# An embedding kernel with eleven instead of seven features looked up on TensorE

## The chip, the cores and the metric

The kernel runs on one core of one Trainium2 chip. Times are microseconds on the device. The kernel before takes 423.02 us, the median of three runs (421.53 to 423.67). The profiled execution, from which all rows below come, took 423.88 us; the profile's span, from the first to the last instruction, is 422.1 us.

## What is computed

2048 samples, 26 features, vectors of 128 values. For each sample the 26 rows are fetched from 26 tables, all products of two of its 27 vectors (26 rows and the dense one) are formed, and three layers follow:

```python
e = stack([tbl_f[ids[:, f]] for f in range(26)], axis=1)       # 2048 x 26 x 128
sd = einsum('bfd,bd->bf', e, dense)                            # 26
ss = einsum('bfd,bgd->bfg', e, e);  pairs = ss[:, iu, ju]      # 325, upper triangle
z = concatenate([dense, sd, pairs], axis=1)
h = concatenate([z, dense], axis=1)                            # 607
h = maximum(h @ W_top1 + b_top1, 0)                            # 512
h = maximum(h @ W_top2 + b_top2, 0)                            # 256
y = h @ W_top3                                                 # 1
```

Sixteen of the tables have fewer than 1300 rows; twelve of them have exactly 1000 rows. The others have 12500 or 125000.

## The kernel before

The samples are taken in eight chunks of 256 (NCHUNK, CHUNK), each in two halves of 128 (Q). The vectors of a chunk stand in vec (128 values on the partitions, sample by sample, V = 27 vectors each), in two buffers.

Two ways lead into vec. SMALL = 7 of the tables with 1000 rows are kept in SBUF, split into table_hi and table_lo, and looked up on TensorE: VectorE compares the ids (wanted, the same on all partitions) with each partition's row numbers and writes one-hot columns (onehots, L542: 256 columns an instruction, eight instructions a feature in two halves of the buffer onehot), and TensorE multiplies them with the table (look_up, L619: eight times hi and lo). The other 19 features (GATHERED, G) are gathered by GpSimd, one indirect DMA for 128 rows of one feature (L262), into rows, and transposed by TensorE in five groups of up to four (transposes, L638). The dense vector is transposed with the last group. Both go through two PSUM banks psT; ScalarE copies each fill into vec (copy_pair, copy_transposes, L405), and t_full and t_copied count the fills. A group of rows may be gathered anew once it has been transposed (L256).

The products of a half chunk are 128 small matmuls, 27 x 26 each, four in the four strips of the array (batch_products, L652); they are taken in four batches of 32 into psG. ScalarE copies the odd batches and VectorE the even ones to gram (copy_products, L405 and L514). SP stores a chunk's products to DRAM in four DMAs (through_dram, L348), waits for them, and loads back what is needed, with pairs on the partitions, in six (L369). The first layer multiplies the dense vector, read out of vec at a stride (w1d, L678), and three tiles of pairs (w1p, L684); the second layer works on high and low parts of its input and weights, three products (L703), for which VectorE makes the low part (lower, L565); the third is L709.

TensorE's order is written out by hand. In step m, four slots for each half chunk, it looks up features of chunk m + 1, transposes groups of the half chunk that follows, does a quarter of the MLP of chunk m - 1 in the second half's slots, and a batch of products. The first chunk's look-ups come ahead of all steps, while the tables are loaded, split by ScalarE (hi) and VectorE (lo), and kept. In the last step the products of the last chunk go through DRAM by halves, and the rest of the MLP follows.

SP's queue holds the ids, the dense rows, the wanted ids of a chunk in two DMAs (L294, 512 and 384 KB), the stores and the loads, in one written order with waits between.

Of the kernel before, what the change touches and what calls it, by code (L numbers as in the profile page):

```python
# [4 lines left out]
FEATURES = 26  # L5
SMALL_ROWS = 1000
SMALL = 7
# [27 lines left out]
def dlrm_tower(nc: bass.Bass, dense, ids, small_ids, tables, w_pairs, w_top1, b_top1, w_top2, b_top2, w_top3, out):  # L35
# [6 lines left out]

    fp32, fp32r, i32 = mybir.dt.float32, mybir.dt.float32r, mybir.dt.int32
    ALU = mybir.AluOpType
# [12 lines left out]
    Q = CHUNK // P  # L68
    S = 4

    E = 1
    STRIPS = S // E
    STRIP = P // STRIPS
    USED = (STRIPS - 1) * STRIP + E * V
    GROUPS = CHUNK // S
    SUBGROUPS = P // S
    BATCH = 8
# [3 lines left out]
    HALF = KS // 2  # L83
# [7 lines left out]
    NT = len(TGROUPS)  # L91
    NPAIRS = (SMALL + 1) // 2
    FIRST_SMALLS = SMALL - SMALL // 2

    QUARTERS = [[0], [1], [2], list(range(3, NT))]

    T_PLACE, PAIR_PLACE, HALF_FILLS = [], [], 0
    for h, ts in enumerate(QUARTERS):
        if h % 2 == 1:
            PAIR_PLACE.append(HALF_FILLS)  # L100
            HALF_FILLS += 1
        for t in ts:
            T_PLACE.append(HALF_FILLS)
            HALF_FILLS += 1
    MLP_FILLS = 4

    START_T = [[t for t in (2 * pair, 2 * pair + 1) if t < NT] for pair in range(NPAIRS)]
    START_PAIR = [pair + sum(len(ts) for ts in START_T[:pair]) for pair in range(NPAIRS)]

    def t_fill(m, q, t):  # L110

        if isinstance(m, int) and m == 0 and q == 0:
            return START_PAIR[t // 2] + 1 + t % 2
        alone = isinstance(m, int) and m == NCHUNK - 1 and q == 1
        return NPAIRS + NT + HALF_FILLS * (Q * m + q - 1) + (t if alone else T_PLACE[t])

    def looked_up(q, h):

        i = BATCHES * q + h
        return i if SMALL == Q * BATCHES or i < SMALL - 1 else {Q * BATCHES - 1: SMALL - 1}.get(i)  # L120

    def small_fill(m, pair):

        if isinstance(m, int) and m == 0:
            return START_PAIR[pair]
        return NPAIRS + NT + HALF_FILLS * (Q * (m - 1) + pair // 2) + PAIR_PLACE[pair % 2]

    def standing(m, u):

        return m if isinstance(m, int) else 2 + u  # L130

    def late(m, q):


        return isinstance(m, int) and m == NCHUNK - 2 and q == 1

    def following(m, u, q):

        if q + 1 < Q:
            return m, u, q + 1  # L140
        return None if isinstance(m, int) and m == NCHUNK - 1 else (m + 1, 1 - u, 0)

# [4 lines left out]
    with ctx:  # L147
# [9 lines left out]
        SLOTS = 2 * Q  # L157
# [652 lines left out]
```

## Time and profile before

| | |
|---|---|
| median of three runs | 423.02 us |
| profiled execution | 423.88 us |
| its span | 422.1 us |
| busy: PE, PEld, DVE, ACT, POOL | 334.8, 284.4, 178.6, 165.6, 292.1 us |
| granted TensorE clock, mean | 0.923 |
| moved by DMA | 43.39 MB |

PE is TensorE's matmuls, PEld its weight loads, DVE VectorE, ACT ScalarE, POOL GpSimd, SP the queue of most DMAs. The busy time of PE is modelled, and matmuls overlap: a matmul's row shows some 0.28 us where the next one starts 0.12 us later. The distance of starts is what a matmul costs in a row of them. The granted clock is 1.00 at 2.4 GHz and 0.50 at 1.2 GHz; a value between is a stretch with both. An fp32 matmul stands as two rows.

### The profile page before, as it was taken

Reading aid. Unit: us, or ns where it says so; the run is one execution under the profiler, and the core shown is the slowest. Engines: PE = TensorE matmul, PEld = TensorE weight load, DVE = VectorE, ACT = ScalarE, POOL = GpSimd, SP = SyncE. Lnnn points to the kernel's source line nnn. Section 1 sums busy time; section 2 is a strip of 40 time slices with the busy share of each in tenths; the row PEclk is TensorE's granted clock in tenths of the full one; section 3 lists DMA queues with packets and bytes.
Section 4 is the critical chain, followed back from the end, with each engine's and each line's share of the span. In section 5 each row is a group of like instructions: output and inputs, shape, how many; then the busy total and the mean of one; then the engine's idle time right before and its main releaser. Section 6 shows DMA issues by size and latency. Waiting matters only on the chain.

```text
span 422.1 us, 13650 instructions
## 1 busy us (share of the span) xinstructions
PE 334.8 (79%) x5824; PEld 284.4 (67%) x5824; DVE 178.6 (42%) x508; ACT 165.6 (39%) x226; POOL 292.1 (69%) x312
## 2 busy tenths in 40 slices
PE   0477588873999858997599688998899859868797
PEld 0366587762787746886488586888688747646685
DVE  1669665563235631366215273356335712310101
ACT  1265244641345431445133344454445423443112
POOL 6777777777777777777777777777777777774000
PEclk9989798998899968999789899999999969997699
DMA  5996544357223443254423635245724431343200
GB/s 89 244 232 176 150 103 112 91 139 131 61 57 100 123 109 92 55 120 130 113 58 64 141 107 107 57 97 129 138 55 102 126 90 55 81 133 74 54 17 0
DMA packets 53611, 43.39 MB, mean 103 GB/s; under 512 B 34312, under 2 KB 47207, under 8 KB 53554
## 3 DMA queue, kind: packets, MB, share of 16 engines
q1 hardware_dynamic: 43810, 22.59, 25.9%
q0 software_dynamic: 9728, 19.94, 16.7%
q8 instruction: 47, 0.77, 0.8%
q14 instruction: 10, 0.08, 0.1%
q10 hardware_dynamic: 16, 0.01, 0.0%
HBM read 36.76 MB, written 5.76 MB: 101 GB/s over the span
## 4 chain that ended last, share of the span: by engine, by line
POOL 57%; issue 21%; PE 12%; DMA 6%; ACT 1%; DVE 1%; POOLq 1%
POOL rows L262 57%; DMA rows<-in_tbl,index 5%; PE psM L684 3%; PE psT L619 2%; PE psM L703 1%; PE psM L678 1%; PE psG L684 1%; PE psG L652 1%; PE psT L638 1%; PE psG L678 1%; ACT vec L405 1%; DVE onehot L542 1%; PE psM L709 0%; DMA index<-in_ids 0%; POOLq L256 0%
## 5 line engine op out<-in xcount | busy, mean ns | idle before, releaser
L262 POOL DMA_INDIRECT rows<-in_tbl,index x304 | 291.1, 957 | 93.4 <-issue 90.9
L405 ACT ACTIVATE vec<-psT 128x256 f32<-128x256 f32 (+2 forms) x144 | 123.0, 974 | 151.0 <-PE psT L638 87.4
L542 DVE TENSOR_SCALAR onehot<-wanted,row_of 125x256 fp32r<-125x256 int32 x448 | 140.5, 383 | 93.9 <-PE psT L619 85.1
L619 PE MATMUL psT<-onehot,table_hi 125*128 125x256 f32 x448 | 125.5, 313 | 40.4 <-DVE table_lo L520 16.0
L619 PEld LDWEIGHTS psT<-onehot,table_hi 125*128 125x128 f32 x448 | 93.0, 208 | 45.2 <-issue 30.9
L619 PE MATMUL psT<-onehot,table_lo 125*128 125x256 f32 x448 | 119.0, 299 | 0.0
L619 PEld LDWEIGHTS psT<-onehot,table_lo 125*128 125x128 f32 x448 | 93.5, 209 | 0.5 <-issue 0.5
L638 PE MATMUL psT<-ident,rows 128*128 128x128 f32 x320 | 53.7, 295 | 39.1 <-DMA rows<-in_tbl,index 28.9
L638 PEld LDWEIGHTS psT<-ident,rows 128*128 128x128 f32 x320 | 38.6, 149 | 45.2 <-DMA rows<-in_tbl,index 19.8
L652 PEld LDWEIGHTS psG<-vec 128*27 128x27 f32 x4096 | 46.4, 109 | 18.3 <-issue 12.5
L652 PE MATMUL psG<-vec 128*27 128x26 f32 x4096 | 55.4, 196 | 2.9 <-ACT vec L405 1.9
L565 DVE SCALAR_TENSOR_TENSOR hid_lo<-psM,hid_hi 128x512 fp32r<-128x512 f32 x14 | 9.7, 692 | 95.5 <-ACT hid_hi L431 56.0
L684 PEld LDWEIGHTS psM<-pairs,w1p 118*128 118x128 f32 (+1 forms) x168 | 36.2, 216 | 17.4 <-issue 12.6
L684 PE MATMUL psM<-pairs,w1p 118*128 118x256 f32 (+1 forms) x168 | 46.4, 416 | 0.0
L678 PE MATMUL psM<-vec,w1d 128*128 128x256 f32 x56 | 30.9, 642 | 1.5 <-issue 1.5
L514 DVE COPY gram<-psG 123x208 f32<-123x208 f32 x32 | 16.9, 528 | 28.3 <-PE psG L652 25.3
L431 ACT ACTIVATE hid_hi<-psM 128x512 fp32r<-128x512 f32 x14 | 8.4, 598 | 50.4 <-PE psM L684 50.4
L405 ACT ACTIVATE gram<-psG 123x208 f32<-123x208 f32 x32 | 17.9, 559 | 7.7 <-PE psG L652 7.1
L405 ACT ACTIVATE table_hi<-gram 125x1024 fp32r<-125x1024 f32 x7 | 7.5, 1068 | 20.4 <-DMA gram<-in_tbl 20.4
L703 PE MATMUL psM<-hid_hi,w_hi 128*128 128x256 f32 x64 | 13.5, 292 | 0.0
L678 PEld LDWEIGHTS psM<-vec,w1d 128*128 128x128 f32 x56 | 11.1, 218 | 2.6 <-issue 1.3
L703 PE MATMUL psM<-hid_lo,w_hi 128*128 128x256 f32 x64 | 12.8, 281 | 0.0
(30 smaller groups left out, 105.4 us busy)
## 6 DMA issues: line engine op xcount, KB each, us to landing
products<-gram SPq DMA_DIRECT2D x28, 175.5 KB
rows<-in_tbl,index POOLq DMA_INDIRECT x304
wanted<-in_small_ids SPq DMA_DIRECT2D x8, 512.0 KB, 8.9
gram<-in_tbl SPq DMA_DIRECT2D x7, 448.0 KB
wanted<-in_small_ids SPq DMA_DIRECT2D x8, 384.0 KB
pairs<-products SPq DMA_DIRECT2D x21, 104.0 KB
rows<-in_r_dense_features SPq DMA_DIRECT2D x16, 64.0 KB
gram<-in_W_top SPq DMA_DIRECT2D x4, 256.0 KB
```

The source lines that it names most:

```text
L262: pool.indirect_dma_start(out=rows[q][:, v * D:(v + 1) * D], out_offset=None, in_=tables[GATHERED[v]], in_offset=bass.IndirectOffsetOnAxis ...
L405: return act.activation(o, i, ACT.Copy)
L431: act.activation(hid1_hi[:, 2 * h:2 * h + 2, :], layer1(m, h)[:, :, :], ACT.Relu).then_inc(mlp_copied, 1)
L514: return dve.tensor_copy(o, i)
L542: last = dve.tensor_scalar(onehot[:, half, k, :], wanted[0:KP, i, :], row_of[0:KP, o:o + 1], None, ALU.is_equal)
L565: dve.scalar_tensor_tensor(hid1_lo[:, 2 * h:2 * h + 2, :], layer1(m, h)[:, :, :], 0.0, hid1_hi[:, 2 * h:2 * h + 2, :].bitcast(fp32), ALU.m ...
L619: last = pe.matmul(psT[bank][:, i % 2 * CHUNK:(i % 2 + 1) * CHUNK], part[:, i, o * D:(o + 1) * D], onehot[:, half, k, :], start=o == 0 and ...
L638: last = pe.transpose(psT[bank][:, v % 4 * P:(v % 4 + 1) * P], rows[q][:, v * D:(v + 1) * D], ident[:, :])
L652: last = pe.matmul(psG[h % 2][strip * STRIP:strip * STRIP + E * V, h // 2 % 2, g * E * W:(g + 1) * E * W], mine, mine.rearrange("d (s v) - ...
L678: pe.matmul(to, w1d[:, j * P:(j + 1) * P], vec[u][:, :].rearrange("d (n s v) -> d s n v", s=S, v=V)[:, :, groups, G], start=True, stop=False)
L684: last = pe.matmul(to, w1p[0:end, t, j * P:(j + 1) * P], mine[0:end, t, samples], start=False, stop=t == KT - 1)
L703: last = pe.matmul(psM[0][:, j, :], w[:, i, j * P:(j + 1) * P], x[:, i, :], start=i == 0 and w is w2_hi and x is hid1_hi, stop=i == J1 - 1 ...
```

## The change

SMALL becomes 11, so 15 features are gathered (four transposed groups for each half chunk) and eleven looked up, in six pairs, the last with one feature. One comparison covers both features of a pair (512 columns); the buffer onehot holds two quarters of a pair (KC = 2 row numbers each), in place of two halves of a feature. The wanted ids are loaded by pairs into three slots; a slot is loaded again when VectorE has written the pair in it. The fills of psT go round four banks, psG has one bank for each of two batches of 64 matmuls, and psM stays. Of the two batches ScalarE copies the first and VectorE the second, the latter between two quarters of a pair. The dense vector is copied out once more, packed, into dense_t for the first layer. The second layer is taken in fp32 with w2 as it is, without the split of hid1. The tables are staged in six places of vec in place of four in gram. TensorE's order, SP's order and the last step are rewritten.

```diff
-SMALL = 7
+SMALL = 11
...
-    BATCH = 8
+    BATCH = 16
...
+    KC = 2
+    CS = KS // KC
...
+    PAIR_OF = [{0: 0, 1: 1, 2: 2, 3: 3}, {0: 4, 2: 5}]
...
+    BANKS = 4
...
+    WANTED_SLOTS = 3
...
-        onehot = sb("onehot", [KP, 2, HALF, CHUNK], fp32r)
+        onehot = sb("onehot", [KP, 2, KC, 2, CHUNK], fp32r)
...
+            def replace_wanted(m, pair):
+                sp.wait_ge(onehot_ready, CS * (NPAIRS * m + pair + 1))
...
+                load_wanted(m + (pair + WANTED_SLOTS) // NPAIRS, (pair + WANTED_SLOTS) % NPAIRS)
...
+            def step(m, u):
...
+                else:
+                    store_products(m - 1, 1 - u, None)
+                refill(m, u, 0)
+                replace_wanted(m + 1, 0)
+                if not first:
+                    load_pairs(m - 1, None)
+                for pair in (1, 2):
+                    replace_wanted(m + 1, pair)
...
+            def last_step(m, u):
+                store_products(m - 1, 1 - u, None)
+                load_pairs(m - 1, None)
+                for q in range(Q):
+                    store_products(m, u, q)
+                    load_pairs(m, q)
...
         def _(act):
+                if G in vs:
+                    copy(dense_t[u][:, :, q * SUBGROUPS:(q + 1) * SUBGROUPS],
+                         bank[:, (len(vs) - 1) * P:len(vs) * P].rearrange("d (n s) -> d s n", s=S))
...
         def _(dve):
+            def onehots(m, pair, parts):
...
+                for c in parts:
+                    if c == 0:
+                        dve.wait_ge(wanted_ready[slot], 16 * (NPAIRS // WANTED_SLOTS * m + pair // WANTED_SLOTS + 1))
...
+                    for k in range(KC):
+                        o = c * KC + k
+                        last = dve.tensor_scalar(onehot[:, c % 2, k, 0:n, :], wanted[0:KP, slot, 0:n, :],
+                                                 row_of[0:KP, o:o + 1], None, ALU.is_equal)
                     last.then_inc(onehot_ready, 1)
...
+            for pair in range(NPAIRS):
+                onehots(0, pair, range(0, 2))
+                for i in range(2 * pair, min(2 * pair + 2, SMALL)):
+                    split(i)
+                onehots(0, pair, range(2, CS))
...
+            def step(m, u):
+                for pair in range(NPAIRS):
+                    onehots(m + 1, pair, range(0, 2))
+                    if pair == 0 and not (isinstance(m, int) and m == 0):
+                        batch(m - 1, 1 - u, 1)
+                    if pair == 4:
+                        batch(m, u, 0)
+                    onehots(m + 1, pair, range(2, CS))
...
         def _(pe):
+            def look_up(m, u, pair):
...
+                for c in range(CS):
+                    pe.wait_ge(onehot_ready, CS * (NPAIRS * m + pair) + c + 1)
+                    for f in range(n):
+                        for k in range(KC):
+                            o = c * KC + k
+                            for part in (table_hi, table_lo):
...
+                    last.then_inc(t_full if c == CS - 1 else onehot_used, 1)
...
-                        pe.matmul(to, w1d[:, j * P:(j + 1) * P],
-                                  vec[u][:, :].rearrange("d (n s v) -> d s n v", s=S, v=V)[:, :, groups, G],
-                                  start=True, stop=False)
+                        pe.matmul(to, w1d[:, j * P:(j + 1) * P], dense_t[u][:, :, groups], start=True, stop=False)
...
-                            for w, x in ((w2_hi, hid1_hi), (w2_lo, hid1_hi), (w2_hi, hid1_lo)):
...
+                            last = pe.matmul(psM[0][:, j, :], w2[:, t, j * P:(j + 1) * P], hid1[:, t, :],
+                                             start=t == 0, stop=t == J1 - 1)
...
+            def step(m, u):
                 for q in range(Q):
+                    for h in range(SLOTS):
+                        if h in PAIR_OF[q]:
+                            look_up(m + 1, 1 - u, PAIR_OF[q][h])
+                        transposes(*following(m, u, q), h)
+                        if q == 1 and not first:
                             mlp(m - 1, 1 - u, h)
+                        if h % 2 == 1:
+                            products_of(m, u, q, h // 2)
...
+            def last_step(m, u):
+                for g in range(BATCHES):
+                    products_of(m, u, 0, g)
+                for t in range(NT):
+                    transposes(m, u, 1, t)
+                for g in range(BATCHES):
+                    products_of(m, u, 1, g)
+                for h in range(MLP_FILLS):
+                    mlp(m - 1, 1 - u, h)
+                for q in range(Q):
+                    for h in range(2):
+                        mlp(m, u, h, q)
                 for h in range(2, MLP_FILLS):
                     mlp(m, u, h)
```

## Rows read from the trace of the kernel before

**Rows 1.** The page's first part: busy time, share of the span, instructions.

```profile
PE 334.8 (79%) x5824; PEld 284.4 (67%) x5824; DVE 178.6 (42%) x508; ACT 165.6 (39%) x226; POOL 292.1 (69%) x312
```

**Rows 2.** The page's fourth part: the chain that ended last, by engine.

```profile
POOL 57%; issue 21%; PE 12%; DMA 6%; ACT 1%; DVE 1%; POOLq 1%
```

**Rows 3.** The page's fifth part: group xcount | busy, mean ns | idle before, releaser.

```profile
L262 POOL DMA_INDIRECT rows<-in_tbl,index x304 | 291.1, 957 | 93.4 <-issue 90.9
```

**Rows 4.** Waits, TensorE for gathers: us in total, times, longest.

```profile
PE psT L638 <- DMA rows<-in_tbl,index: 28.9, 9, 7.1
```

**Rows 5.** By step: stretch, us, busy (PE PEld DVE ACT POOL), clock, DMA, GB/s.

```profile
49.30:82.10 32.80, 29.46 (x664) 26.73 (x664) 21.09 (x64) 15.86 (x21) 24.87 (x27) 0.87 0.46 113
...
281.00:323.20 42.20, 38.81 (x726) 32.58 (x725) 20.70 (x62) 19.57 (x28) 31.96 (x34) 1.00 0.48 107
323.20:376.60 53.40, 44.52 (x924) 36.90 (x924) 18.74 (x55) 22.63 (x32) 40.29 (x44) 0.94 0.35 95
```

**Rows 6.** Timeline, TensorE: a look-up's first matmul, transposes, products (start, us).

```profile
281.00 0.38 PE L619 MATMUL psT<-onehot,table_hi 125*128 125x256 f32 x1
...
282.98 0.60 PE L638 MATMUL psT<-ident,rows 128*128 128x128 f32 x4
283.51 1.39 PE L652 MATMUL psG<-vec 128*27 128x26 f32 x64
```

**Rows 7.** Timeline, TensorE, start phase: two look-ups in a row, then transposes.

```profile
36.37 0.38 PE L619 MATMUL psT<-onehot,table_hi 125*128 125x256 f32 x1 [0.32 <-ACT vec L405]
...
39.00 0.36 PE L619 MATMUL psT<-onehot,table_hi 125*128 125x256 f32 x1 [0.48 <-DVE onehot L542]
...
41.21 0.60 PE L638 MATMUL psT<-ident,rows 128*128 128x128 f32 x4
```

**Rows 8.** VectorE by line: duration ns min/median/max, first and last start, forms.

```profile
L542 DVE TENSOR_SCALAR onehot<-wanted,row_of x448: 316/343/595, 11.5 to 365.7; 125x256 fp32r<-125x256 int32 x150
...
L565 DVE SCALAR_TENSOR_TENSOR hid_lo<-psM,hid_hi x14: 691/692/692, 116.3 to 402.2; 128x512 fp32r<-128x512 f32 x14
```

**Rows 9.** Timeline, TensorE, waits for ScalarE's copies: first and last of four.

```profile
289.37 0.38 PE L619 MATMUL psT<-onehot,table_hi 125*128 125x256 f32 x1 [0.88 <-ACT vec L405]
...
320.93 0.66 PE L638 MATMUL psT<-ident,rows 128*128 128x128 f32 x4 [0.34 <-ACT vec L405]
```

**Rows 10.** Timeline, TensorE: the first layer, half of its first quarter.

```profile
300.80 1.09 PE L678 MATMUL psM<-vec,w1d 128*128 128x256 f32 x2
301.71 1.48 PE L684 MATMUL psM<-pairs,w1p 118*128 118x256 f32 x6
303.03 1.10 PE L678 MATMUL psM<-vec,w1d 128*128 128x256 f32 x2
```

**Rows 11.** Timeline, TensorE, last step: a half chunk's products in one go.

```profile
391.14 3.03 PE L652 MATMUL psG<-vec 128*27 128x26 f32 x256 [1.88 <-ACT vec L405]
```

**Rows 12.** Timeline, SP: stores and loads near the end; landing of wanted ids.

```profile
365.17 4.28 SPq L348 DMA_DIRECT2D products<-gram  x4
373.53 3.75 SPq L369 DMA_DIRECT2D pairs<-products  x6
383.54 3.56 SPq L348 DMA_DIRECT2D products<-gram  x4
389.74 3.73 SPq L369 DMA_DIRECT2D rows<-products  x6
...
DMA to landing us min/median/max: 8.2/8.9/10.2
```

**Rows 13.** Timeline, TensorE: the last half chunk's first layer begins.

```profile
409.82 0.71 PE L678 MATMUL psG<-vec,w1d 128*128 128x128 f32 x2
```

**Rows 14.** Timelines, start: a split; the first step's look-up and transposes.

```profile
17.99 1.23 DVE L520 TENSOR_TENSOR table_lo<-gram,table_hi 125x1024 fp32r<-125x1024 f32 x1 [2.07 <-ACT table_hi L405]
...
49.28 0.55 PE L619 MATMUL psT<-onehot,table_hi 125*128 125x256 f32 x1 [4.16 <-DVE onehot L542]
...
52.84 1.05 PE L638 MATMUL psT<-ident,rows 128*128 128x128 f32 x4
```

More of the change, by code:

```diff
@@ L265, in gather @@
                             ).then_inc(rows_ready[q][t], 16)
-            def step(m, u, first, last):
+            def step(m, u):
                 for q in range(Q):
@@ L461, in step, with batch @@
[L461 to L470 removed]
+            def batch(m, u, q):
+                act.wait_ge(gram_full, BATCHES * (Q * m + q) + 1)
+                if q == 0 and not (isinstance(m, int) and m < 2):
+                    act.wait_ge(gram_stored, 16 * STORES * (m - 1))
+                at = q * SUBGROUPS
+                copy(gram[u][0:USED, :, at:at + BATCH].rearrange("a b n -> a n b"),
+                     psG[0][0:USED, 0:BATCH * W].rearrange("a (n b) -> a n b", n=BATCH)).then_inc(gram_copied[0], 1)
@@ L471, in step @@
+            def step(m, u):
+                first = isinstance(m, int) and m == 0
+                for q in range(Q):
+                    for h in range(SLOTS):
+                        if h in PAIR_OF[q]:
+                            copy_pair(m + 1, 1 - u, PAIR_OF[q][h])
+                        copy_transposes(*following(m, u, q), h)
+                        if q == 1 and not first:
                             mlp(m - 1, h)
-                        if h % 2 == 1 and not late(m, q):
-                            batch(m, u, q, h)
+                        if h == 1:
+                            batch(m, u, q)
@@ L535, in onehots @@
                             dve.wait_ge(onehot_used, used)
-                        elif i == 0:
+                        elif pair == 0:
                             dve.wait_ge(t_full, small_fill(m - 1, NPAIRS - 1) + 1)
                         else:
-                            dve.wait_ge(t_full, small_fill(m, i // 2 - 1) + 1)
-                    for k in range(HALF):
-                        o = half * HALF + k
-                        last = dve.tensor_scalar(onehot[:, half, k, :], wanted[0:KP, i, :], row_of[0:KP, o:o + 1], None,
-                                                 ALU.is_equal)
+                            dve.wait_ge(t_full, small_fill(m, pair - 1) + 1)
@@ L759, in _ @@
             for pair in range(NPAIRS):
-                for i in range(2 * pair, min(2 * pair + 2, SMALL)):
-                    look_up(0, 0, i)
-                for t in START_T[pair]:
-                    transposes(0, 0, 0, t)
+                if pair < NT:
+                    transposes(0, 0, 0, pair)
+                look_up(0, 0, pair)
             over_chunks(pe, step, last_step)
```

471 lines of the change are left out of this document (172 added, 299 removed).

## The prediction

> **What bounds the kernel now.** I read the page's busy shares first: TensorE 79%, GpSimd 69%, VectorE 42%, ScalarE 39% [rows 1]; the busiest engine by that list is not the one that bounds. The chain that ended last says which does: over half of it is GpSimd's gathers, and a fifth is "issue", time in which an engine waits for nothing that is seen [rows 2]. Both belong to one group: 304 gathers of 957 ns with 0.30 us of issue before each (90.9 us over 304) [rows 3], so 1.26 us for one and some 382 us for all of them, nearly the whole span. TensorE gets its rows late: its transposes wait 28.9 us, in nine places, for a gather's data [rows 4]. The table by step shows it too: the step from 281.0 to 323.2, for which GpSimd had run ahead, took 42.2 us with TensorE at the full clock, and the step after it, with 15% more TensorE work, 53.4 [rows 5]. The six steps from 82.1 to 376.6 average 49.1 us [rows 5]. So there are two clocks in this kernel: GpSimd's 38 gathers in a step, 47.9 us, and TensorE's own work, 42.2.
>
> **Gathers and TensorE, per step.** With 15 gathered features for 128 samples instead of 19, GpSimd needs 30 x 1.26 = 37.8 us in a step. This is below TensorE's 42.2 of before, so the step is from now on what TensorE's order takes, and I work it out from that 42.2 us step.
>
> Look-ups. One feature is 16 matmuls and takes 1.98 us to the next instruction [rows 6]; seven are 13.9. Afterwards a pair is 32 matmuls in four quarters, of which only two are written ahead; the third can be written only when the first is consumed. The trace has this pattern once, in the start phase, where two features follow each other: 36.37 to 41.21, 4.84 us, with a stop of 0.5 us for VectorE's next half [rows 7]. What it becomes hangs on the new VectorE instruction, 512 columns wide, which the trace does not show. Bounds: 0.34 us (what 256 columns take now) and 0.69 (512 columns from PSUM) [rows 8]. From 512 to 1024 columns an instruction of one element per step grows by 1.04 ns a column, 692 to about 1226 [rows 8, 14], leaving 158 ns fixed; 256 columns would be 425 ns by that line, but the comparisons take 343 [rows 8]. So they run on a steeper-than-one rate, and I add half a column's time: 343 + 133 = 0.48 us. With 1.04 ns a column it would be 0.61.
>
> The Trainium skill, VectorE: DVE Perf Modes, section "Mode 2×_2P — use both read ports for one tensor", says that a one-source instruction with source and destination in SBUF handles two fp32 elements a cycle. The 343 ns row leans to it; by that rule the sum is the one below, and at one element a cycle it is the third rival's.
>
> A quarter of two such instructions, 0.42 us apart, lasts 0.9 us. TensorE consumes the first quarter by 1.2 us (0.22 to the second matmul, six of 0.1175, 0.28 for the last), the third is there at 2.25 against 2.1 without a wait, and the fourth is in time: a pair takes 4.2 us. The eleventh feature alone, with half quarters, takes 2.6 (two short waits). Per step 5 x 4.2 + 2.6 = 23.6, rounded lead-ins 0.2: 23.8 against 13.9, **+9.9**. Bounds 21.8 (no waits: eleven of 1.98) and 26.4 (0.61 us: a pair takes 4.7).
>
> Transposes. Two groups of four fewer, 0.53 us each with the step to the next [rows 6]: **-1.0**.
>
> First layer. The four matmuls with w1d read the dense vector at a stride from vec and take 0.91 us each time, while three others of 256 columns take 1.32, so 0.44 each [rows 10]. From the packed dense_t they should cost 0.44: **-1.9**. Its two extra copies of 128 columns a step are ScalarE's, which was busy for 19.6 of the 42.2 us [rows 5].
>
> Second layer. 24 short matmuls at the look-ups' pace of 0.1175 us with their lead are 3.0 [rows 6]; eight fp32 ones of 0.44 take 3.6: **+0.6**. VectorE's two splits of 0.69 us go with it [rows 8], and the cover for mlp 3 goes: it now comes 0.5 us behind its predecessor's last matmul with only a transpose group between, while ScalarE's two activations need about 1.2: **+0.7**.
>
> PSUM. Four waits for ScalarE's copy, 0.34 to 0.88 us, stand in that step, 2.9 together [rows 9]. With four banks in place of two, every fill waits for the one four back: **-2.9**. Next late are the quarters, counted above.
>
> Products. The same 256 matmuls, in four batches and not eight. The eight took 7.2 us in that step, the slowest 1.3; half a step's in one go took 3.03 [rows 11]. I take 6.8, **-0.4**, bounds 5.8 and 7.6. The copies grow to 416 columns, one in two on VectorE as before; they sit between the second and third quarter of pairs 0 and 4, where VectorE waits for TensorE anyway. If that cover failed it would be 0.8 us, twice a step.
>
> Sum: 42.2 + 9.9 - 1.0 - 1.9 + 0.6 + 0.7 - 2.9 - 0.4 = **47.2 us a step**. Against the 49.1 of before that is a gain of 1.9 only. The step in which no first chunk is behind (no MLP, 3 x 3.5 + 0.95 + 0.7 = 12.2 less) takes 35.0, where before 32.8 [rows 5].
>
> Moved on SP's queue: the ids of a pair are asked for when the pair three before it is written, 256 KB each. In a step SP first issues four stores (4.3 us [rows 12]), dense and index, then the ids of pair 3, at about 8 us; 384 or 512 KB land after 8.2 to 10.2 us [rows 12], half of that after an estimated 5 to 7, so at 13 to 15; the pair's first quarter is due at 15. I take nothing, with up to 2 us a step as the upper bound. The load of pairs stands ahead of pair 4's ids and is as close.
>
> **Start.** Before, the second table's split ended at 19.2, and the first step's look-ups began at 49.3 [rows 14]. Now the first look-up is of a pair and needs two tables; 256 KB fewer ids stand ahead of them, half a table's bytes and an estimated 1.6 us, so it begins at 17.6. From then on a pair's period is a chain: TensorE consumes the fourth quarter, VectorE writes the next pair's second (0.9) and splits two tables (2 x 1.14 to 1.23), and only then TensorE goes on. At the full clock 4.4 + 0.9 + 2.4 = 7.7 us; at 1.2 GHz, as the look-up at 49.3 ran after TensorE had waited 4.16 us (3.56 us for its sixteen matmuls, in a step with a granted clock of 0.87 [rows 5, 14]), 7.1 + 0.9 + 2.4 = 10.4. TensorE now idles some 2.9 us in each period. I take the middle, 9.05: five periods are 45.3, and 3.8 for the single feature and w1d: the first step begins at **66.7**, against 49.3. Bounds 60 and 74.
>
> **Tail.** From the last step's begin it is SP's row of round trips: VectorE's copy 0.9, stores 4.3, landing 4.1, loads 3.75, then twice 3.5 + 2.6 + 3.7 for the half chunks [rows 12]: 32.7, landing 2.9, and from the last half's first layer to the end 12.3 now [rows 13], 11.9 after. **47.5 us** against 45.5 (376.6 to 422.1 [rows 5]); the sixth chunk's MLP, 13 us, fits before it.
>
> **Total.** 66.7 + 35.0 + 6 x 47.2 + 47.5 = 432.4 us of span; the profiled execution lay 1.8 above its span (423.88 to 422.1), so **434 us**. That execution is 0.9 above the median of the three runs, within their spread.
>
> **Rivals.**
> 1. TensorE waits for no quarter: VectorE's 512 columns in 0.37 us or less. The look-ups then cost 21.8, 1.9 less in each of seven steps, and 0.3 in each of five start periods: 434 - 15 = 419, faster. For it: VectorE was busy for only 20.7 of the 42.2 us [rows 5]. Against it: a third quarter cannot be begun before the first is consumed, and no wide VectorE row is that short. It decides from 1.5 us a step on.
> 2. The start and the steps as worked out: 434.
> 3. VectorE's instruction at one element per step, 0.61 us: a pair 4.7, the step 2.6 longer, the start 4: 434 + 22 = 456. For it the 692 ns row; against it the 343.
> 4. The ids come late: 2 us in each of seven steps, 448. For it SP's four stores ahead; against it that only the part beyond the deadline costs.
> 5. The change doesn't free TensorE from the gathers: their data comes as late as before, the step stays at 49.1, 447. Against it GpSimd's 37.8 us are 9 less than TensorE's step.
>
> **How the numbers follow.** About 0.5% (2 us) is what a measurement can tell from no change. Chances: forecast 0.55, of which 0.05 would end faster and 0.09 the same, by a start near 60 and a step near 46; rival 1 0.18 (0.02 of it the same); rival 3 0.12; rival 4 0.12; rival 5 0.03. So faster 0.21, same 0.11, slower 0.68. The range: the start -7 to +7, six steps of -1 to +1.5, and into rival 1 and rival 4 and 3: 416 to 454.
>
> **What would show it.** GpSimd no longer in the chain, idle before gathers; the pair's 32 matmuls in about 4.2 us with one short wait for onehot; that instruction at 0.48 us; w1d's matmuls at the time of w1p's; the first step's look-ups at 60 to 74 us; steps near 47. A step below 46 or a start below 60 would make it wrong to the fast side; a VectorE instruction over 0.55 us, or waits for wanted, to the slow side.

## The result, and the profile after

The kernel after takes 444.73 us (median of four runs, 440.47 to 446.68), against 422.37 of the kernel before beside it: a ratio of 1.051, with a 95% interval of 1.043 to 1.060. It is slower, as forecast, by about twice what was forecast. The profiled execution took 445.24 us and its span is 443.4, where 432.4 was expected. Times of one kernel spread by up to 3%, and the traces below of the kernel with 4 of 15 gathers and of the one with the strided read are of executions over 1.5% above the fastest of their kernel.

From the page (busy time, chain by engine, and the gathers' group with the idle time before it), which answers to [rows 1 to 3]:

```profile
PE 374.2 (84%) x6208; PEld 334.2 (75%) x6208; DVE 193.9 (44%) x415; ACT 171.1 (39%) x197; POOL 247.3 (56%) x248
...
PE 74%; issue 11%; DVE 9%; ACT 3%; DMA 2%; POOL 1%; DVEq 0%
...
L236 POOL DMA_INDIRECT rows<-in_tbl,index x240 | 246.2, 1026 | 128.9 <-issue 69.0
```

The gathers are gone from the chain (57% before, 1% now), and TensorE holds three quarters of it. The waits by engine (us in total, times, longest) show the same from GpSimd's side, and answer to [rows 4]:

```profile
POOL rows L236 <- PE psT L604: 58.9, 27, 9.3
...
PE psG L622 <- issue: 16.2, 11, 3.0
...
PE psT L587 <- DVE onehot L521: 5.7, 23, 0.4
PE psM L663 <- ACT hid L430: 4.8, 8, 0.9
```

Now GpSimd waits for TensorE, 58.9 us; TensorE's waits for gathered rows inside the steps, 28.9 us before, are gone. What TensorE does wait for in its steps is, above all, "issue": nothing that the profile names, in the products' line (L622). By step (stretch, us, busy time of PE, PEld, DVE, ACT, POOL, clock, DMA share, GB/s), beside [rows 5]:

```profile
63.01:99.25 36.24, 35.08 (x721) 31.98 (x721) 22.44 (x51) 16.79 (x19) 23.61 (x24) 0.95 0.52 124
99.25:147.20 47.95, 45.05 (x780) 39.73 (x773) 22.50 (x50) 20.58 (x24) 36.98 (x37) 1.00 0.55 111
147.20:195.60 48.40, 44.68 (x774) 39.67 (x773) 21.71 (x50) 19.78 (x23) 31.13 (x32) 1.00 0.47 101
195.60:248.67 53.07, 44.83 (x777) 39.71 (x773) 23.07 (x51) 19.80 (x23) 31.19 (x32) 0.99 0.41 95
248.67:298.80 50.13, 46.82 (x772) 42.14 (x772) 21.52 (x49) 19.84 (x23) 28.85 (x29) 0.95 0.38 90
298.80:350.60 51.80, 45.96 (x777) 41.17 (x773) 22.35 (x50) 19.78 (x23) 29.84 (x31) 0.97 0.43 93
350.60:397.30 46.70, 44.76 (x870) 40.14 (x873) 21.33 (x47) 19.93 (x23) 17.09 (x17) 1.00 0.30 67
397.30:443.40 46.10, 33.86 (x588) 28.35 (x576) 2.27 (x4) 11.49 (x18) 0.00 (x0) 0.89 0.24 49
```

Each step begins with its first look-up, the last with its products. TensorE is busy for 44.7 to 46.8 us in each of the six steps from 99.25 to 397.30, and yet they last from 46.7 to 53.1, 49.7 on average: what differs between them is mostly idle time. Where it lies is read from TensorE's timeline; its rows answer to [rows 6, 9, 11] (start, us, the group, and in brackets the idle time before it and what ended it):

```profile
24.55 0.38 PE L587 MATMUL psT<-onehot,table_hi 125*128 125x256 f32 x1 [2.80 <-DVE table_lo L498]
33.63 0.35 PE L587 MATMUL psT<-onehot,table_hi 125*128 125x256 f32 x1 [3.08 <-issue]
...
109.04 1.48 PE L622 MATMUL psG<-vec 128*27 128x26 f32 x120
111.56 0.25 PE L622 MATMUL psG<-vec 128*27 128x26 f32 x8 [1.05 <-issue]
...
116.65 0.36 PE L587 MATMUL psT<-onehot,table_hi 125*128 125x256 f32 x1
120.91 0.60 PE L604 MATMUL psT<-ident,rows 128*128 128x128 f32 x4
121.44 1.55 PE L622 MATMUL psG<-vec 128*27 128x26 f32 x128
...
159.21 0.38 PE L622 MATMUL psG<-vec 128*27 128x26 f32 x26 [1.18 <-issue]
174.28 0.28 PE L587 MATMUL psT<-onehot,table_lo 125*128 125x256 f32 x1 [0.79 <-issue]
206.78 0.78 PE L622 MATMUL psG<-vec 128*27 128x26 f32 x55 [0.62 <-issue]
220.75 0.25 PE L622 MATMUL psG<-vec 128*27 128x26 f32 x6 [1.90 <-issue]
248.67 0.57 PE L587 MATMUL psT<-onehot,table_hi 125*128 125x256 f32 x1 [3.74 <-issue]
262.39 0.38 PE L622 MATMUL psG<-vec 128*27 128x26 f32 x26 [0.74 <-issue]
277.69 0.28 PE L587 MATMUL psT<-onehot,table_lo 125*128 125x256 f32 x1 [0.83 <-issue]
310.23 0.66 PE L622 MATMUL psG<-vec 128*27 128x26 f32 x55 [1.16 <-issue]
324.88 0.25 PE L622 MATMUL psG<-vec 128*27 128x26 f32 x6 [3.04 <-issue]
```

The first two rows are pairs of the start; the idle time of 33.63 there is not among the stops counted below. In the others two things are to be seen. A batch of 64 products stands as 128 rows (two for one fp32 matmul). The batch at 121.44 runs through; the one at 109.04 stops after 120 of 128 rows, with 8 left, and goes on 1.05 us later, though it needs nothing that it didn't need at its start. And the stops keep to their places in the program: 26, 55 and 6 rows from the end of a batch and inside one look-up, in the loop's first pass (159 to 221) and again in its second (262 to 325). With one more at 298.60 (0.15) they are 9.84 us in products and 1.62 in look-ups, and with the 3.74 at the border of the two passes 15.2 us in six steps.

### The profile page after: what moved, and what is told of

Read it like the earlier page. It is cut to its first block, busy times and chain, and to the rows that moved or that the text cites. A ratio compares the mean times of both kernels' runs of the same rounds, so it can differ in the third digit from the quotient of the medians.

```text
span 443.4 us, 14386 instructions
## 1 busy us (share of the span) xinstructions
PE 374.2 (84%) x6208; PEld 334.2 (75%) x6208; DVE 193.9 (44%) x415; ACT 171.1 (39%) x197; POOL 247.3 (56%) x248
## 4 chain that ended last, share of the span: by engine, by line
PE 74%; issue 11%; DVE 9%; ACT 3%; DMA 2%; POOL 1%; DVEq 0%
PE psT L587 36%; PE psG L622 11%; PE psM L651 8%; DVE onehot L521 7%; PE psM L658 6%; PE psT L604 5%; PE psM L647 3%; DMA rows<-in_tbl,index 2%; PE psM L663 2%; ACT vec L397 2%; DVE table_lo L498 1%; PE psG L651 1%; ACT hid L430 1%; POOL rows L236 1%; DVE gram L546 1%
## 5 line engine op out<-in xcount | busy, mean ns | idle before, releaser
L236 POOL DMA_INDIRECT rows<-in_tbl,index x240 | 246.2, 1026 | 128.9 <-issue 69.0
L521 DVE TENSOR_SCALAR onehot<-wanted,row_of 125x512 fp32r<-125x512 int32 (+1 forms) x384 | 166.1, 481 | 142.8 <-PE psT L587 130.3
L587 PE MATMUL psT<-onehot,table_hi 125*128 125x256 f32 x704 | 192.9, 309 | 25.2 <-issue 9.9
L397 ACT ACTIVATE vec<-psT 128x512 f32<-128x512 f32 x112 | 123.9, 1191 | 167.8 <-PE psT L587 164.1
L587 PE MATMUL psT<-onehot,table_lo 125*128 125x256 f32 x704 | 182.2, 293 | 1.6 <-issue 1.6
L587 PEld LDWEIGHTS psT<-onehot,table_hi 125*128 125x128 f32 x704 | 142.1, 202 | 39.5 <-issue 16.7
L587 PEld LDWEIGHTS psT<-onehot,table_lo 125*128 125x128 f32 x704 | 142.7, 203 | 0.0
L622 PE MATMUL psG<-vec 128*27 128x26 f32 x4096 | 53.8, 193 | 20.5 <-issue 16.2
L622 PEld LDWEIGHTS psG<-vec 128*27 128x27 f32 x4096 | 45.3, 104 | 32.1 <-issue 27.1
L604 PE MATMUL psT<-ident,rows 128*128 128x128 f32 x256 | 39.9, 284 | 14.9 <-DMA rows<-in_tbl,index 14.9
L604 PEld LDWEIGHTS psT<-ident,rows 128*128 128x128 f32 x256 | 31.7, 147 | 16.1 <-issue 14.9
L651 PE MATMUL psM<-pairs,w1p 118*128 118x256 f32 (+1 forms) x168 | 42.2, 388 | 0.0
L658 PE MATMUL psM<-hid,w 128*128 128x256 f32 x128 | 29.1, 381 | 0.0
L658 PEld LDWEIGHTS psM<-hid,w 128*128 128x128 f32 x128 | 23.6, 190 | 3.3 <-ACT hid L427 0.4
L397 ACT ACTIVATE gram<-psG 123x416 f32<-123x416 f32 x16 | 14.7, 921 | 19.4 <-PE psG L622 19.4
L647 PE MATMUL psM<-dense_t,w1d 128*128 128x256 f32 x56 | 17.3, 391 | 0.0
```

Of the source, the lines that this page charges most:

```text
L236: pool.indirect_dma_start(out=rows[q][:, v * D:(v + 1) * D], out_offset=None, in_=tables[GATHERED[v]], in_offset=bass.IndirectOffsetOnAxis ...
L397: return act.activation(o, i, ACT.Copy)
L521: last = dve.tensor_scalar(onehot[:, c % 2, k, 0:n, :], wanted[0:KP, slot, 0:n, :], row_of[0:KP, o:o + 1], None, ALU.is_equal)
L587: last = pe.matmul(psT[bank][:, f * CHUNK:(f + 1) * CHUNK], part[:, 2 * pair + f, o * D:(o + 1) * D], onehot[:, c % 2, k, f, :], start=f = ...
L604: last = pe.transpose(psT[bank][:, v % 4 * P:(v % 4 + 1) * P], rows[q][:, v * D:(v + 1) * D], ident[:, :])
L622: last = pe.matmul(psG[g][STRIP * s:STRIP * s + V, n * W:(n + 1) * W], vec[u][:, at:at + V], vec[u][:, at:at + W], start=True, stop=True)
```

## The experiments

Times are medians, and ratios stand against the kernel before, timed beside each. The kernel before took 422.37 to 423.89 us there, so a difference against the kernel after is good to some 2 us.

**The bound of before.** The kernel before, with four gathers fewer in each half chunk from the second chunk on (the four keep the first chunk's rows, so part of the gathering is left out):

```diff
-                        if v < G:
+                        if v < 15 or (v < G and isinstance(m, int) and m == 0):
                             pool.indirect_dma_start(
...
```

> The kernel before, with TensorE's work as it was, but from the second chunk on only 15 of its 19 features are gathered for each half chunk; the four others keep the first chunk's rows. This is the change's saving on GpSimd alone. If the gathers bound the kernel before, the steps fall from 49.1 us on average to the 42 of TensorE's own work and the waits for gathered rows at the end go: 422 - 40 = 380 to 388. If TensorE's own order was as near a bound, less than 15 us are gained: above 407.

390.89 us, ratio 0.928 (0.922 to 0.933): 31.5 us less: 3 us above the first expectation, and far below the second. The gathers were what bound the kernel before, as [rows 2, 3] say. No wait of TensorE for gathered rows is left in this trace, so 391 us is about what TensorE's work of before takes without them.

**The waits in the products.** First the kernel after with the same products issued 32 at a time, in each of the four slots, into the same two banks:

```diff
-                        if h % 2 == 1:
-                            products_of(m, u, q, h // 2)
+                        products_of(m, u, q, h // 2, (h % 2,))
...
```

> The changed kernel, but its batches of 64 products are issued 32 at a time, one half in each of the four slots, as long runs of products as before the change. Theory A: 64 products in a row (some 256 instructions in 1.7 us) run ahead of TensorE's supply of instructions, which is what the 9.8 us of waits in the middle of batches in steps 1 to 6 are. Then these waits fall to 2 us or less, the steps come down from 49.7 to some 48.2 us, and the time from 445 to 435 or 438. Theory B: the waits come from elsewhere (other transfers that hold up the fetch, the place in the loop), not from the length of a batch: the time stays within 2 us of 445, and waits of 1 to 3 us stand in the products or beside them as before.

432.04 us (430.17 to 433.95), ratio 1.021 (1.015 to 1.027): 12.7 us less than the kernel after. Its waits are now:

```profile
PE psG L622 <- issue: 9.7, 8, 2.4
...
PE psM L664 <- ACT hid L430: 1.9, 2, 0.9
```

6.1 of those 9.7 us stand in the last step, where the products still run in a row; in the six steps 9.84 us have become 2.83. The wait for hid has gone from 4.8 us to 1.9 as well, as there are now products between the second layer and the third, and TensorE's waits for onehot from 5.7 to 2.9. So of the 12.7 us some 7 are the stops in the batches of the six steps; the rest is mostly what the spread products cover.

Then the other way: all 128 products of a half chunk in a row, in the last slot (ScalarE's copy of the first batch moves with them).

```diff
-                        if h % 2 == 1:
-                            products_of(m, u, q, h // 2)
+                        if h == SLOTS - 1:
+                            for g in range(BATCHES):
+                                products_of(m, u, q, g)
...
```

> The kernel after, but all 128 products of a half chunk are issued in a row in the last slot, not 64 in each of two slots (ScalarE's copy of the first batch moves with them). Theory A: TensorE runs out of instructions in long runs of tiny matmuls, and the longer the run the more it waits; spreading them in 32s gave 12.7 us back, so joining them should cost about as much again, 2 us a step: 455 us, with waits of 1 to 3 us in the middle of the runs that end on nothing. Theory B: the waits in the batches of 64 come from something else that falls into them by chance (such as a transfer on the same memory): then one run of 128 has no more of them than two of 64, and the time stays at 442 to 447 us.

480.66 us (476.01 to 483.49), ratio 1.129 (1.120 to 1.137): 36 us more than the kernel after, where theory A expected 10. The waits:

```profile
PE psG L622 <- issue: 41.0, 20, 3.8
```

They have grown by 24.8 us, and TensorE's busy time from 374.2 to 386.8 us, with the granted clock at 0.908 on average in place of 0.954. The two together are 37.4 us, and the span grew by 36.7. So the direction is theory A's, and the size beyond it: the waits in the six steps' products grow faster than the length of the run, from 2.8 us (32) to 9.8 (64) and 30.0 (128).

A lower clock follows long stops in the kernel after as well. These stretches lie behind its two longest, which end at 248.67 and 324.88 (columns as in the table by step):

```profile
249.00:253.50 4.50, 4.50 (x22) 4.50 (x22) 1.76 (x4) 0.00 (x0) 0.00 (x0) 0.50 0.65 147
326.00:329.00 3.00, 3.00 (x16) 3.00 (x16) 1.72 (x5) 0.00 (x0) 0.00 (x0) 0.50 0.00 0
```

The granted clock of 0.50 is 1.2 GHz in place of 2.4: the pair at 248.67 takes 6.3 us and the one at 325.10 takes 5.4, where 4.2 to 4.5 is usual.

Last, whether other transfers cause it: the kernel after with 4 of 15 gathers from the second chunk on (the other rows keep the first chunk's values, so gathering is left out).

```diff
-                        if v < G:
+                        if v < G and (v % 4 == 0 or (isinstance(m, int) and m == 0)):
                             pool.indirect_dma_start(
...
```

> The kernel after, but from the second chunk on only one gather of each transposed group is made, 4 of 15 for a half chunk; the other rows keep the first chunk's values. It asks whether TensorE's waits in the middle of its product batches come from the transfers of the gathers (theory B) or from its own use of instructions (theory A). A: those waits stay, some 15 us of waits that end on nothing, and the time stays at 440 to 446 us, as the gathers are off the chain. B: they fall by more than half, and the time to 430 to 436 us.

438.97 us (433.58 to 440.47), ratio 1.034 (1.026 to 1.042), between the two expectations. TensorE's timeline shows the stops at the same places, with the same numbers of rows left (26, 55, 6, in both passes), but of other lengths:

```profile
161.47 0.38 PE L622 MATMUL psG<-vec 128*27 128x26 f32 x26 [0.59 <-issue]
...
207.52 0.66 PE L622 MATMUL psG<-vec 128*27 128x26 f32 x55 [1.01 <-issue]
220.76 0.25 PE L622 MATMUL psG<-vec 128*27 128x26 f32 x6 [1.52 <-issue]
...
310.14 0.66 PE L622 MATMUL psG<-vec 128*27 128x26 f32 x55 [0.29 <-issue]
```

Products' waits are 13.0 us in all, against 16.2, and 6.1 against 9.8 in the six steps, where the gathers were left out. Where TensorE stops is set by the program, not by the gathers' transfers. Whether these set a part of the length isn't shown: in the four runs below that make all gathers and leave the order of the batches of 64 alone, such waits in the six steps are 6.8 to 8.6 us, so 6.1 is not far outside of what other edits give.

**The third quarter.** The kernel after with the one-hot buffer in four parts of one row number each, in place of two of two, so that VectorE can be three parts ahead (same size):

```diff
-    KC = 2
+    KC = 1
...
-        onehot = sb("onehot", [KP, 2, KC, 2, CHUNK], fp32r)
+        onehot = sb("onehot", [KP, 4, KC, 2, CHUNK], fp32r)
...
```

> The changed kernel, but the buffer of one-hot columns, of the same size, is handled in four parts of one row number each in place of two parts of two, so that VectorE can refill a part while TensorE is in the next. If the quarters' hand-over costs TensorE 0.3 us a pair and 0.6 for the single feature, as the prediction had it, a pair goes from 4.3 to some 4.0 us, a step gets 1.9 to 2.1 us shorter, and the time falls by 13 us to 432. If the hand-over is hidden, or twice the semaphores cost as much, nothing changes: 443 to 447.

434.25 us (427.53 to 436.04), ratio 1.030 (1.025 to 1.034), 10.5 less. TensorE's waits for onehot inside matmuls, 5.7 us in 23 before the edit, are now:

```profile
PE psT L587 <- DVE onehot L521: 0.8, 2, 0.5
```

Most pairs take 3.82 to 3.88 us where they took 4.1 to 4.5. The waits for quarters are there in the kernel after, and without them some 10 us are gained; rival 1, by which TensorE waits for no quarter, put that at 15. Not all of it lies where rival 1 had it: the profiled execution is the fastest of the five, with a span of 425.7 us, and of the 17.7 us that this is shorter, 7.7 lie ahead of the first step, which begins at 55.32 in place of 63.01 (rival 1: 1.5), and nearly all of the rest in the seven steps (rival 1: 13.3).

**The start.** The kernel after, where VectorE, from the second pair on, splits a pair's two tables before it writes the pair's first two quarters rather than after:

```diff
-                onehots(0, pair, range(0, 2))
+                if pair == 0:
+                    onehots(0, pair, range(0, 2))
                 for i in range(2 * pair, min(2 * pair + 2, SMALL)):
                     split(i)
+                if pair != 0:
+                    onehots(0, pair, range(0, 2))
```

> The changed kernel, but in the start phase VectorE splits a pair's tables before it writes the pair's first two quarters, not after, from the second pair on. If the period of the start is a chain (the pair's last quarter consumed, one quarter written, two splits, next pair), the splits now lie beside TensorE's last two quarters: some 1.2 us less in each of five periods, the first step's look-ups begin near 57 us in place of 63, and the time is 439. If the start is paced by the tables' arrival, the look-ups begin at 63 as before: 445.

437.01 us (433.94 to 443.85), ratio 1.035 (1.030 to 1.040), 7.7 less. The timeline of the start, from the second pair's first matmul:

```profile
23.91 0.35 PE L590 MATMUL psT<-onehot,table_hi 125*128 125x256 f32 x1 [1.41 <-DVE onehot L521]
30.32 0.36 PE L590 MATMUL psT<-onehot,table_hi 125*128 125x256 f32 x1 [1.55 <-DVE onehot L521]
36.75 0.35 PE L590 MATMUL psT<-onehot,table_hi 125*128 125x256 f32 x1 [1.55 <-DVE onehot L521]
```

The period falls to 6.4 us, from 9.1 between the same two pairs of the kernel after (24.55 and 33.63 above): the chain of splits that the prediction named was there. That is 2.7 us less a period, not the 1.2 expected, and the first step begins at 52.32 us, where 57 was expected.

**The dense vector.** The kernel after, with the first layer reading the dense vector at a stride out of vec again:

```diff
-                        pe.matmul(to, w1d[:, j * P:(j + 1) * P], dense_t[u][:, :, groups], start=True, stop=False)
+                        pe.matmul(to, w1d[:, j * P:(j + 1) * P], vec[u][:, :].rearrange("d (n s v) -> d s n v", s=S, v=V)[:, :, groups, G], start=True, stop=False)
```

> The kernel after, but the first layer reads the dense vector out of vec at a stride again, as the kernel before did (the packed copy dense_t is still made, and not used). The prediction gave the packed read 1.9 us a step: four matmuls of 0.91 against 0.44 us, all in TensorE's own row. If that is right: 444.7 + 7 x 1.9 = 458 us, and the rows of those matmuls are about 0.9 us for two passes. Rival: the strided read only shows so long because of what stands before it in the queue, and nothing is lost: 443 to 447 us.

457.53 us (456.28 to 466.25), ratio 1.082 (1.077 to 1.087): 12.8 more than the kernel after, against 13.3 expected. The group of that line (busy time, mean ns of one row):

```profile
L647 PE MATMUL psM<-vec,w1d 128*128 128x256 f32 x56 | 30.8, 640 | 0.0
```

In the kernel after it is 391 ns (shown in the next section). The packed copy is worth about its term.

**VectorE's copies.** The kernel after, with ScalarE copying both batches:

```diff
-            def batch(m, u, q):
+            def batch(m, u, q, g):
...
-                act.wait_ge(gram_full, BATCHES * (Q * m + q) + 1)
+                act.wait_ge(gram_full, BATCHES * (Q * m + q) + g + 1)
...
```

> The kernel after, but ScalarE copies both batches of products of a half chunk, VectorE none. The prediction took VectorE's copies (0.9 us, between two quarters of a pair) to be covered, so no change: 443 to 447 us. Rival: they hold up the quarters that TensorE waits for, 0.8 us twice a step, and their removal gives 0.8 x 2 x 7 = 11 us: 434 us. A third way: ScalarE's queue, with 0.9 us more twice a step ahead of its copies of look-ups, becomes late: over 447, with TensorE's waits for vec grown by as much.

442.34 us (441.07 to 453.89), ratio 1.044 (1.037 to 1.051): no difference from the kernel after that these runs can tell. VectorE's copies, 898 ns each, were covered where they stood.

**All three edits at once.** Spread products, four parts, splits first (all as shown above; the split isn't repeated here):

```diff
-    KC = 2
+    KC = 1
...
-                        if h % 2 == 1:
-                            products_of(m, u, q, h // 2)
+                        products_of(m, u, q, h // 2, (h % 2,))
...
```

> The kernel after with three of the single edits at once: products issued 32 at a time in each slot, the one-hot buffer in four parts of a quarter's half, and at the start the tables split ahead of a pair's first columns. If the three terms are separate and add: 444.7 - 12.7 - 10.5 - 7.7 = 414 us, 2% under the kernel before. Rival: they share waits (one wait gone shows the next), and about two thirds is left: 424 us.

412.51 us (411.25 to 414.88), ratio 0.978 (0.972 to 0.984). By the medians the three terms add up (30.9 expected, 32.2 measured) and turn the change into a gain. Stage by stage not all of them do: the first step begins at 54.68 us, against 52.32 with the splits first alone and 55.32 with the four parts alone, so at the start these two give one gain and not two. What is next late then stands in the waits of this kernel:

```profile
DVE onehot L521 <- DMA wanted<-in_small_ids: 23.2, 10, 6.0
...
PE psT L590 <- DVE onehot L521: 12.9, 10, 3.3
```

VectorE waits for the ids of a pair: 23.2 us, against 7.6 in the kernel after, of which 6.0 and 5.8 are one wait at the very start. That is rival 4's mechanism, which in the kernel after was hidden under the rest. Its price is small as yet: of TensorE's 12.9 us of waits for VectorE, 9.1 stand at the start, up to the first matmul of the first step, and only 3.8 later.

**One feature instead of four.** The kernel before with eight features looked up and 18 gathered, nothing else:

```diff
-SMALL = 7
+SMALL = 8
...
-        hid2 = sb("hid2", [P, J2, CHUNK])
+        hid2 = gram[0][:, :, :, :].rearrange("p e v n -> p (e v n)")[:, 2 * KS * D:2 * KS * D + J2 * CHUNK].rearrange("p (t n) -> p t n", t=J2)
```

> The kernel before with one more feature looked up (8) and 18 instead of 19 gathered, nothing else of the change (hid2 moves into an unused part of a products buffer to make room). If the gathers are the bound of before, 36 x 1.26 = 45.4 us a step against 47.9: 7 x 2.5 = 17 us less, some 2 to 3 more at the start for the eighth table: 407 us; by the run with four gathers fewer, which gave 31.5 us, a quarter of that less the start: 417 us. Taken: 407 to 417. Rival: TensorE's step with one more look-up, 42.2 + 2 = 44.2, meets the gathers already and waits as often as before: 420 to 425.

413.48 us (411.4 to 419.91), ratio 0.974 (0.968 to 0.981). To this, the packed dense vector, as in the change:

```diff
+                if G in vs:
+                    copy(dense_t[u][:, :, q * SUBGROUPS:(q + 1) * SUBGROUPS],
+                         psT[t_fill(standing(m, u), q, t) % 2][:, (len(vs) - 1) * P:len(vs) * P].rearrange("d (n s) -> d s n", s=S))
...
-                                  vec[u][:, :].rearrange("d (n s v) -> d s n v", s=S, v=V)[:, :, groups, G],
+                                  dense_t[u][:, :, groups],
```

> The kernel before with eight features looked up, as in the run before this, and one more part of the change: the dense vector copied out once more, packed, for the first layer. With 18 gathers GpSimd ended its last gather 46 us ahead of the end, against 36 in the kernel before, so TensorE is now the later of the two by 10 us. The packed read took 13 us off the kernel after: here it should give those 10 and no more, as then the gathers bind again: 403 to 406 us. Rival: the two extra copies stand in ScalarE's queue ahead of the copies that TensorE waits for (29 us of waits for vec in that run), and eat it: 410 to 415 us.

403.70 us (402.12 to 407.63), ratio 0.958 (0.952 to 0.964). And to that, four banks for the fills, with two product batches in one bank:

```diff
-        psT = [pb(f"psT{i}", [P, 512]) for i in range(2)]
-        psG = [pb(f"psG{i}", [P, 2, 512]) for i in range(2)]
+        psT = [pb(f"psT{i}", [P, 512]) for i in range(4)]
+        psG = [pb(f"psG{i}", [P, 2, 256]) for i in range(2)]
```

> The run with eight look-ups and the packed dense vector, and four PSUM banks for the fills of look-ups and transposes in place of two, as in the change (each of the two product banks then holds two batches, and waits for the copy of the batch two before). The prediction gave the four banks 2.9 us a step, the waits for ScalarE's copy. If the gathers bind by then: no more than 1 to 3 us below the run with two banks, 402 to 405 us, and the waits for vec fall from some 29 us to under 5. Rival: the products' waits take their place: the time stays.

401.70 us (400.71 to 402.32), ratio 0.950 (0.945 to 0.954): 21 us under the kernel before, and the fastest here that makes every gather. TensorE's waits with two banks and with four:

```profile
PE psT L643 <- ACT vec L407: 19.3, 16, 6.2
...
PE psT L624 <- ACT vec L407: 14.2, 17, 1.3
...
PE psT L643 <- DMA rows<-in_tbl,index: 4.9, 2, 4.8
```

```profile
PE psT L643 <- DMA rows<-in_tbl,index: 19.6, 8, 5.7
...
PE psG L657 <- issue: 11.0, 11, 1.5
```

33.5 us of waits for ScalarE's copies went, and only 2 us of the time. Of what took their place, the waits for gathered rows are the largest part, 14.7 us more, and the products' waits for "issue" the next, 11.0 in place of 3.9, so the rival of this run holds in part too. The gathers and TensorE's order with eight look-ups come near each other here. The parts of the change that take work or waits off TensorE were worth having, and four more look-ups were too many in the order in which the change has them.

## Why the prediction was right or wrong

The direction and the reason for it held: the gathers stop binding, and TensorE's own order, with four more look-ups in it, is no shorter than the gathers were. The time, 434, was 10.7 us short, within its range. That it was no more is luck: the six steps took 14.9 us more than worked out, and the start and the tail 5.1 less. By its own terms:

| term | predicted, us | measured |
|---|---|---|
| start of the first step | 66.7 | 63.0 |
| step with no MLP | 35.0 | 36.2 |
| each of six steps | 47.2 | 49.7 |
| tail | 47.5 | 46.1 |
| span | 432.4 | 443.4 |

- **The step that failed: "Products. ... I take 6.8, -0.4, bounds 5.8 and 7.6".** In place of that, the products' stretches (from the first row of L622 to the next row of another line, summed over six steps, without the wait at the border of the two passes) are 52.9 us, 8.8 a step: 1.6 of it waits for "issue" in the middle of batches, and 7.2 without them, within the bounds. What failed is that stops were put at nothing. (The eight batches of the 42.2 us step, by the same reading, took 7.5 us, not 7.2.) The step took the price of a batch of 64 from rows of 32 and from one run of 256 rows that went through [rows 11]. That it did was luck: in each of the three kernels above with eight look-ups the same run stops once, for 1.5 to 2.1 us, and the two such runs in the last step of the kernel after stop three times, for 2.0 to 2.2 us. The two runs that spread and joined the products show the cost and its sign.
- Another 0.9 us a step is also "issue": 3.74 once at the border of two passes of the loop and 0.8 in each of two look-ups. The kernel before had the first of these as well, 4.04 us at 237.96; the prediction took its 42.2 us from a step without one. All waits for "issue" together are 2.5 us a step, as much as the whole miss (49.7 against 47.2).
- Look-ups: predicted 23.8 a step, measured 24.8, or 24.6 without the two waits inside them. Half a microsecond of that is the two pairs at 1.2 GHz behind the longest stops. The pair at 116.65 takes 4.26, predicted 4.2. VectorE's wide comparison takes 505 ns, predicted 480 (bounds 343 and 692), which rules out rival 3:

```profile
L521 DVE TENSOR_SCALAR onehot<-wanted,row_of 125x512 fp32r<-125x512 int32 x320 | 145.9, 505 | 73.9 <-PE psT L587 61.4 <-DMA wanted<-in_small_ids 7.6 <-issue 2.9
...
L521 DVE TENSOR_SCALAR onehot<-wanted,row_of 125x256 fp32r<-125x256 int32 x64 | 20.1, 365 | 68.9 <-PE psT L587 68.9
...
L647 PE MATMUL psM<-dense_t,w1d 128*128 128x256 f32 x56 | 17.3, 391 | 0.0
...
L546 DVE COPY gram<-psG 123x416 f32<-123x416 f32 x16 | 14.4, 898 | 74.6 <-PE psG L622 74.6
```

  (Groups by form; the row of L647 belongs to the point after this one.) 256 columns more cost 140 ns, 0.55 ns a column, about half of the 1.04 of the one-element rows. The Trainium skill, VectorE: DVE Perf Modes, section "Mode 2×_2P — use both read ports for one tensor", says that an instruction with a single source, with source and destination in SBUF, makes two results a cycle, for fp32 too. The half price of a column agrees with it.
- The rest of a step (transposes, three layers, their waits) was to be 47.2 - 23.8 - 6.8 = 16.6 and is 15.4. Of it, the packed dense vector is right: 0.44 us a matmul, 1.73 a step. Waits for ScalarE's copies into vec are gone from the steps. The wait ahead of the third layer was put at 0.7 and is 0.49. So the terms beside "issue" miss by 0.4 up in products, 0.8 up in look-ups and 1.2 down here; that they cancel is luck.
- Start: the first look-up began 2.0 us earlier than worked out, at 15.64, and a period was 8.7 us, not 9.05. The chain was the predicted one.
- Tail: 46.1 against 47.5, but not by the path that the prediction had, SP's row of round trips. The chain that ended last runs through TensorE's products, their three waits for "issue" (6.3 us), the transposes and the layers. It holds no wait for a load, and the last chunk's first layer (L647 into psG) follows the chunk before it at once:

```profile
427.37 1.02 PE psM L663 x4
428.40 0.42 PE psG L647 x2
```

  SP's last loads were issued by 429.1, so its trips ran beside this chain. That the number is close is luck in part.
- Rivals: 1 didn't come true, as TensorE does wait for quarters, but the cost that it names is there; 3 is ruled out by the 505 ns; 4 is hidden in this kernel and shows once the rest is faster; 5 is refuted by GpSimd's 58.9 us of waits for TensorE.

## What to carry to other kernels

When work moves from the engine that binds to the next one, move as much as makes the two meet, and no more: one feature alone gained 10 us, and four, with all that came with them, lost 22. Nine and ten weren't tried, and with the three edits eleven gained 10 as well, so the best number for a well-tuned order isn't known. Put long matmuls between long runs of tiny ones: batches of 64 products in a row, in place of twice 32, cost 12.7 us, some 7 of them in stops and most of the rest in waits that the spread products cover. And when a step's time is composed of an engine's rows, look in the waits for those that end on "issue", as a rearranged order has its own.

## What the runs showed of the hardware that was not expected

TensorE stops in long runs of tiny matmuls, for 0.15 to 3.0 us in the kernel after, at places that mostly stay the same between passes of a loop and between kernels with the same order of matmuls; the lengths differ. Near each of the stops from 99 to 330 us the DMA view shows one packet of a queue named "instruction". In the half microsecond from 322.0 (packets, MB, share of the engines):

```profile
q8 instruction: 1, 0.02, 11.6%
```

From 99 to 330 us there are thirty such packets, one in 7.7 us on average, and all 11 waits for issue in that stretch end 1.6 to 3.8 us after the start of a microsecond with a packet in it (that of 324.88 after 322, that of 220.75 after 217). The step from 147.20 to 195.60 has six packets and 774 + 773 rows of TensorE's matmuls and weight loads, 258 for a packet; a batch of 64 products is 128 + 128 rows and runs, where it doesn't stop, in 1.2 to 2.5 us, while the 32 + 32 of a pair's look-up take 4.3. The reading that fits is that such a batch uses instructions faster than they come in. The length of the runs was tried; the packets themselves were not, so the link to them is argued from these rows.

The Trainium skill, Runtime: NRT & Kernel Launch, section "Instruction fetch mechanics", says that instructions come in blocks of 16 KiB, 256 instructions each, over a DMA queue that the engine's sequencer drives, and that the cost of going from one block to the next is mostly hidden. The block agrees with the 258 rows a packet (0.84 MB in 51 packets on the page of the kernel after). If the reading above is right, the cost isn't hidden in these runs of matmuls, where TensorE's waits are 9.7 to 41.0 us. The same section says that a taken branch out of the fetched window makes the engine wait for a fetch. The waits at the loop's border, 4.04 us before and 3.74 after, agree with it; no run here left the loop out.
